# Merged blocks, a moved wait for stored rows, an earlier clearing of the counts table, and scatters given out anew in a graph network of four layers

### Which function is being tuned?

```python
edge_index = jnp.stack([src, dst])
x = x + _L0_gnn_ref(_layernorm(x, axis=-1), L0_gnn_W_neigh, L0_gnn_W_self, L0_gnn_b_self, src, dst)
x = x + _L0_ffn_ref(_layernorm(x, axis=-1)[None], ...)[0]
x = x + _L1_gnn_ref(_layernorm(x, axis=-1), ...)
x = x + _L1_ffn_ref(_layernorm(x, axis=-1)[None], ...)[0]
x = x + _L2_gnn_ref(_layernorm(x, axis=-1), src, dst, edge_weight, ...)
x = x + _L2_ffn_ref(_layernorm(x, axis=-1)[None], ...)[0]
x = x + _L3_gnn_ref(_layernorm(x, axis=-1), ..., edge_index)
x = x + _L3_ffn_ref(_layernorm(x, axis=-1)[None], ...)[0]

# _L0_gnn_ref: mean of the neighbours' rows
neigh_sum = jax.ops.segment_sum(feat[src], dst, num_segments=N_NODES)
h_neigh = (neigh_sum / jnp.maximum(deg, 1.0)[:, None]) @ W_neigh.T
return feat @ W_self.T + b_self + h_neigh

# _L1_gnn_ref: attention over the edges, softmax for each destination
ex = jnp.exp(alpha - amax[dst])
attn = ex / jnp.maximum(denom[dst], 1e-10)
out = jax.ops.segment_sum(h_src * attn[..., None], dst, num_segments=n)

# _L2_gnn_ref: weighted sum over the edges, then two products
agg = jax.ops.segment_sum(edge_val[:, None] * h[edge_col], edge_row, num_segments=N)
out = agg + bias_l + x @ weight_r + bias_r

# _L3_gnn_ref: two convolutions, each a segment_sum over the same edges
# _L3_ffn_ref: one hidden layer, a router, one expert of eight for each node
H = jax.nn.gelu(xf @ W1 + b1, approximate=False)
probs = jax.nn.softmax((H @ Wg + bg) / TEMP, axis=-1)
assign = jnp.argmax(probs, axis=-1)
```

### What does the change do?

Five things are done. (1) The counts table is cleared beside the sums of layer 0, in 55 pieces with the 108 of the weights table, and no longer beside the softmax; the iota that numbers the edge groups moves into the first block. (2) The scatters are given out anew: 13 in the block of neighbours, 66 instead of 36 in the softmax, fewer in the first feed-forward (108 instead of 118 beside its hidden layer), in the attention front (20 instead of 36) and in the second feed-forward. (3) The block that adds the experts' rows in layer 1 is merged into the block of the experts. (4) The two blocks of layer 2's graph sum become one, and its scatters run through. (5) In the last layer the wait for the stored hidden rows moves from the gate block to the routing block; their ring has two places instead of three and lies in the last eighth of the experts' weights, which is loaded in the routing block.

```diff
@@ load_graph, gpsimd
+            nc.gpsimd.iota(g.shares[:, :], [[1, GROUPS], [0, 2]], base=NODES, channel_multiplier=0, allow_small_or_imprecise_dtypes=True).then_inc(numbered, 1)
+            pool.wait_ge(numbered, 1)
@@ layer0_sums, sync
+            no_edges = g.counts.rearrange("(r n) o -> r (n o)", n=BLANK)
+            clears += [(no_edges[k * P:(k + 1) * P, :], zeros[:, 0:BLANK // 2].bitcast(BF16)) for k in range(SRC * CELLS // (BLANK * P))]
...
-                for to, of in clears[2 * c:2 * c + 2]:
+                for to, of in clears[len(clears) * c // NG0:len(clears) * (c + 1) // NG0]:
                     sp.dma_start(to, of).then_inc(zeroed, 16)
-            for to, of in clears[2 * NG0:]:
-                sp.dma_start(to, of).then_inc(zeroed, 16)
             sp.wait_ge(zeroed, 16 * len(clears))
@@ layer0_sums, gpsimd
-            nc.gpsimd.iota(own[:, :], [[1, GROUPS], [0, 2]], base=NODES, channel_multiplier=0, allow_small_or_imprecise_dtypes=True).then_inc(numbered, 1)
@@ layer0_neighbours
+SOON = 13
+        @block.gpsimd
+        def _(pool):
+            place_weights(nc, g, pool, 0, SOON)
@@
-PLACED = (20, 138, 174, 210, 358, 374, 390)
-COUNTED = (97, 302, 336, 348, 374)
+PLACED = (33, 141, 161, 227, 375, 391, 407)
+COUNTED = (112, 300, 336, 348, 370)
@@ layer0_ffn
-                place_weights(nc, g, pool, 0, PLACED[0])
+                place_weights(nc, g, pool, SOON, PLACED[0])
@@ edge_softmax
-        @block.sync
-        def _(sp):
-            sp.wait_ge(blank, 1)
-            for c in range(ST):
-                if c >= LANES:
-                    landed(sp, zeroed, c - LANES)
-                sp.dma_start(g.counts[c * P * CELLS:(c + 1) * P * CELLS, :].rearrange("(p n) o -> p (n o)", p=P), no_edges[:, :]).then_inc(zeroed[c % LANES], 16)
-            for c in range(ST - LANES, ST):
-                landed(sp, zeroed, c)
-
         @block.gpsimd
         def _(pool):
-            nc.gpsimd.memset(no_edges[:, :], 0.0).then_inc(blank, 1)
             nc.gpsimd.iota(dist[:, :], [[-1, P]], base=0, channel_multiplier=1).then_inc(diff, 1)
             place_weights(nc, g, pool, PLACED[2], PLACED[3])
@@ layer1_ffn, experts, sync (and the same adds at the end of its vector part)
+                for s in range(2):
+                    sp.wait_ge(stored[s], 16 * NR * (E // 2))
+                for (lo, hi), piece in zip(pieces, back_in):
+                    sp.dma_start(g.acc[:, lo:hi, :], r.back[lo * P:hi * P, :].rearrange("(t p) d -> p t d", p=P)).then_inc(piece, 16)
...
-        collect_rows(nc, g, "sw", r, 1, [g.acc])
@@ layer3_ffn
+        RING = 2
...
-                RING, HALVES = 3, 2 * ST
-                rows_out = gb("rows_out", [P, RING, H3])
+                rows_out = wd[:, NF - 1, :].rearrange("p (k h) -> p k h", k=RING)
+                experts = of_experts[0:NF - 1] + [(bd, across(a.l3f_bd))]
...
-                    for k in range(RING):
-                        sp.wait_ge(rows_stored[k], 16 * ((ST - 1 - k) // RING + 1))
                     sp.wait_ge(experts_in, 16 * len(experts))
...
-            route(nc, g, "top_route", logits, 1, None, None, r, None, None)
+            def last_of_experts(sp):
+                for k in range(RING):
+                    sp.wait_ge(rows_stored[k], 16 * ((ST - 1 - k) // RING + 1))
+                sp.dma_start(*of_experts[NF - 1]).then_inc(last_in, 16)
+                sp.wait_ge(last_in, 16)
+
+            route(nc, g, "top_route", logits, 1, None, None, r, None, None, meanwhile=last_of_experts)
@@ layer 2, gpsimd of weighted_products (layer2_sums' engines' parts follow in the same block)
-            place_counts(nc, g, pool, COUNTED[0], COUNTED[1])
+            place_counts(nc, g, pool, COUNTED[0], COUNTED[2])
@@ layer 2, tensor, the products that were a block of their own
+            def turn(t):
+                if t >= 4:
+                    pe.wait_ge(placed, t - 3)
+                else:
+                    pe.wait_ge(lifted, 8 + t + 1)
```

More of the change, by code:

```diff
@@ L81, in load_graph @@
         g.x_in = [sem(f"x_in{k}") for k in range(3)]
-        consts, ident0, win = sem("consts"), sem("ident_cleared"), sem("win_ready")
+        consts, ident0, win, numbered = sem("consts"), sem("ident_cleared"), sem("win_ready"), sem("own_numbered")
         win_sum, step = sem("win_sum"), sem("window_step")
@@ L459 @@
 KEYS = 1
+BLANK = 1520
 def layer0_sums(nc, g, a, table, w_self, b_self, inv):
@@ L480, in layer0_sums @@
         zeroed, weights_in, shared = sem("weights_zeroed"), sem("weights_in"), sem("shared")
-        cleared, negated, far, hot, summed, added, rows_in_, row_key, stored, step, numbered, last_seen, lined, spread, ones_cast = (sem(n) for n in (
-            "cleared", "negated", "far", "hot", "tile_summed", "tile_added", "rows_in", "row_key", "stored", "step", "numbered", "last_seen", "lined", "spread", "ones_cast"))
+        cleared, negated, far, hot, summed, added, rows_in_, row_key, stored, step, last_seen, lined, spread, ones_cast = (sem(n) for n in (
+            "cleared", "negated", "far", "hot", "tile_summed", "tile_added", "rows_in", "row_key", "stored", "step", "last_seen", "lined", "spread", "ones_cast"))
         matched, counted, turned, lifted, product, used, done = (sem(n) for n in (
@@ L660, in _ @@
                                     in_groups(g.ps[7][:, 0:ET - 2])[:, :, 1:2].to_broadcast([P, GROUPS - 1, 2]), ALU.is_equal).then_inc(step, 1)
-            dve.wait_ge(numbered, 1)
-            nc.vector.tensor_tensor(own[:, :], own[:, :], dstf[:, :], ALU.subtract).then_inc(step, 1)
+            nc.vector.tensor_tensor(own[:, :], g.shares[:, :], dstf[:, :], ALU.subtract).then_inc(step, 1)
             dve.wait_ge(step, 10)
@@ L1391, in edge_softmax @@
         goes_on = sb("goes_on", [P, 2, P])
-        blank, zeroed = sem("blank"), [sem(f"counts_zeroed{k}") for k in range(LANES)]
-        no_edges = sb("no_edges", [P, CELLS], BF16)
         block = stack.enter_context(nc.Block(g.tag + "edge_softmax"))
@@ L1646, with route @@
     pass
-def route(nc, g, name, logits, picks, capacity, slots, r, src, table, place=None):
+def route(nc, g, name, logits, picks, capacity, slots, r, src, table, place=None, meanwhile=None):
     with ExitStack() as stack:
@@ L1684, in _ @@
         def _(sp):
+            if meanwhile is not None:
+                meanwhile(sp)
             if table is None:
@@ L1872, in put_rows @@
     return nc.gpsimd.indirect_dma_start(r.back, bass.IndirectOffsetOnAxis(ap=r.put[:, t:t + 1].bitcast(U32), axis=0), y, None)
[L1875 to L1915, removed]
 def norm_gate(nc, g, name, wg, pairs, bias, logits, out, zeros, clears, g_cols=None, b_cols=None, start=None, place=None):
@@ L2117, in layer1_ffn @@
             rows, xt, ht, y = sb2("rows", [P, 2, NR, D]), sb2("xt", [P, 2, SLOTS]), sb2("ht", [P, NF, SLOTS]), sb2("y", [P, 2, NR, D])
+            pieces = [(lo, min(lo + 4, NT)) for lo in range(0, NT, 4)]
+            back_in, collected = [sem(f"back_in{c}") for c in range(len(pieces))], sem("collected")
             block = s2.enter_context(nc.Block(g.tag + "experts"))
@@ L2234, in _ @@
                         dve.wait_ge(guarded, NR * e + n + 1)
+                for (lo, hi), piece in zip(pieces, back_in):
+                    dve.wait_ge(piece, 16)
+                    nc.vector.tensor_tensor(g.x[:, lo:hi, :], g.x[:, lo:hi, :], g.acc[:, lo:hi, :], ALU.add).then_inc(collected, 1)
+                dve.wait_ge(collected, len(pieces))
             @block.gpsimd
@@ L2457, in layer3_ffn @@
         r = new_route(nc, g, stack, "top", 1, T3 * P, weighs=True)
+        RING = 2
+        rows_stored, last_in = [nc.alloc_semaphore(g.tag + f"rows_stored{k}") for k in range(RING)], nc.alloc_semaphore(g.tag + "last_in")
         w1, b1, wd, bd = sb("w1", [P, 2, H3]), sb("b1", [P, NF]), sb("wd", [P, NF, E * D]), g.acc[:, :, :].rearrange("p t d -> p (t d)")[:, 0:E * D]
@@ L2476, in layer3_ffn @@
                 block = s2.enter_context(nc.Block(g.tag + "gate"))
-                RING, HALVES = 3, 2 * ST
-                rows_turned, rowed, experts_in, rows_stored = sem("rows_turned"), sem("rowed"), sem("experts_in"), [sem(f"rows_stored{k}") for k in range(RING)]
-                rows_out = gb("rows_out", [P, RING, H3])
-                experts = [(wd[:, f, :].rearrange("p (e h) -> p e h", e=E), a.l3f_wd[:, f * P:(f + 1) * P, :].rearrange("e p h -> p e h")) for f in range(NF)]
-                experts += [(bd, across(a.l3f_bd))]
+                HALVES = 2 * ST
+                rows_turned, rowed, experts_in = sem("rows_turned"), sem("rowed"), sem("experts_in")
+                rows_out = wd[:, NF - 1, :].rearrange("p (k h) -> p k h", k=RING)
+                of_experts = [(wd[:, f, :].rearrange("p (e h) -> p e h", e=E), a.l3f_wd[:, f * P:(f + 1) * P, :].rearrange("e p h -> p e h")) for f in range(NF)]
+                experts = of_experts[0:NF - 1] + [(bd, across(a.l3f_bd))]
                 EARLY = 4
```

(69 more changed lines are left out.)

### Where does the old version spend its time?

One profiled execution on the slowest core, in us unless ns is written; L12 is line 12 of the kernel. 1 busy time (PEld: TensorE's weight loads), 2 busy tenths in 40 slices (PEclk: granted clock), 3 DMA queues, 4 the chain that ended last, 5 costly groups with the idle time before them and its releaser, 6 DMA issues. The chain is left out here.

```text
span 3494.1 us, 49028 instructions
## 1 busy us (share of the span) xinstructions
PE 2924.1 (84%) x15083; PEld 2135.4 (61%) x15109; DVE 2045.6 (59%) x4851; ACT 1156.3 (33%) x2529; POOL 2036.5 (58%) x2061
## 2 busy tenths in 40 slices
PE   4878878896899999439994996999749979899688
PEld 3666666785555555229992664555639955457577
DVE  7666666974788888899995445100254444214432
ACT  4555552332222222339992221000123311104210
POOL 5777774876777777675555774677567722000064
PEclk9999999998999999759997998999869989999889
DMA  6555553102899988826654233654042254436253
GB/s 196 181 185 184 186 187 121 47 1 67 237 268 264 264 261 258 302 99 199 199 164 146 82 129 121 206 155 131 6 159 66 69 192 159 151 99 207 97 172 107
DMA packets 286321, 552.64 MB, mean 158 GB/s; under 512 B 63009, under 2 KB 181734, under 8 KB 285558
## 3 DMA queue, kind: packets, MB, share of 16 engines
q1 hardware_dynamic: 203238, 390.67, 33.6%
q0 software_dynamic: 82832, 158.84, 16.2%
HBM read 375.63 MB, written 174.69 MB: 157 GB/s over the span
## 5 line engine op out<-in xcount | busy, mean ns | idle before, releaser
L162 POOL DMA_INDIRECT edge_weights<-shares,share_cell x416 | 459.3, 1104 | 223.0 <-PE bank L1575 119.3
L153 POOL DMA_INDIRECT edge_counts<-repeats,count_cell x416 | 412.1, 991 | 144.6 <-issue 116.5
L535 POOL DMA_INDIRECT layer_gnn_sum_rows<-xn_rows,src_cols x416 | 414.5, 996 | 126.6 <-issue 112.0
L1249 POOL DMA_INDIRECT layer_gnn_s_rows<-gat_rows,src_cols x416 | 399.1, 959 | 149.2 <-issue 116.4
L1297 PE MATMUL bank<-layer_gnn_h_nodes,layer_gnn_s_onehot_t 128*128 x1664 | 483.4, 413 | 0.9 <-DVE layer_gnn_s_onehot_t L1318 0.2
L599 PE MATMUL bank<-layer_gnn_sum_onehot,layer_gnn_sum_rows 128*128 128x256 f32 x832 | 269.2, 406 | 94.2 <-DMA layer_gnn_sum_rows<-xn_rows,src_cols 85.0
L1297 PEld LDWEIGHTS bank<-layer_gnn_h_nodes,layer_gnn_s_onehot_t 128*128 128x128 f32 x1664 | 282.8, 189 | 79.4 <-issue 3.8
L1307 ACT ACTIVATE layer_gnn_s_enc<-bank 128x256 f32<-128x256 f32 x416 | 159.4, 383 | 412.7 <-PE bank L1290 406.0
L2867 PE MATMUL bank<-layer_gnn_b_weights,xn_nodes 128*128 128x391 f32 x768 | 254.7, 493 | 33.0 <-DMA layer_gnn_b_weights<-edge_weights 33.0
L1574 PE MATMUL bank<-layer_gnn_w_onehot,layer_gnn_w_part 128*128 128x256 f32 x832 | 250.8, 384 | 12.8 <-DVE layer_gnn_w_part L1619 12.2
L736 DVE TENSOR_TENSOR edge_sums_turned<-edge_sums_turned,bank 128x512 f32 x208 | 143.0, 687 | 158.8 <-PE bank L600 155.7
(11 more groups left out here) (651 smaller groups left out, 6136.0 us busy)
## 6 DMA issues: line engine op xcount, KB each, us to landing
kept_rows<-layer_gnn_s_rows SPq DMA_DIRECT2D x104, 512.0 KB, 4.2
layer_gnn_w_rows<-kept_rows SPq DMA_DIRECT2D x104, 512.0 KB, 4.3
edge_weights<-layer_gnn_sum_zeros SPq DMA_DIRECT2D x108, 400.0 KB
layer_gnn_b_weights<-edge_weights SPq DMA_DIRECT2D x54, 782.0 KB, 4.5
layer_gnn_gcn_sum_counts<-edge_counts SPq DMA_DIRECT2D x50, 836.0 KB, 4.5
layer_gnn_s_dst_across<-in_dst_row SPq DMA_DIRECT2D x104, 256.0 KB
edge_counts<-layer_gnn_no_edges SPq DMA_DIRECT2D x25, 836.0 KB, 8.4
layer_ffn_e_w<-in_l1f_w SPq DMA_DIRECT2D x16, 1024.0 KB
```

The costliest lines, as they stand in the source:

```text
L153: nc.gpsimd.indirect_dma_start(g.counts, bass.IndirectOffsetOnAxis(ap=g.cell[:, sent(t):sent(t) + 1].bitcast(U32), axis=0), g.repeats[:, s ...
L162: nc.gpsimd.indirect_dma_start(g.weights, bass.IndirectOffsetOnAxis(ap=g.share_cell[:, sent(t):sent(t) + 1].bitcast(U32), axis=0), g.share ...
L535: nc.gpsimd.indirect_dma_start(rows[:, t % U, :], None, table, bass.IndirectOffsetOnAxis(ap=g.srcc[:, t:t + 1].bitcast(U32), axis=0)).then ...
L1249: nc.gpsimd.indirect_dma_start(rows[:, t % U, :], None, htable, bass.IndirectOffsetOnAxis(ap=g.srcc[:, t:t + 1].bitcast(U32), axis=0)).the ...
```

### How fast was the old version?

| | before |
|---|---|
| median of 3 runs, us | 3500.55 (3499.79 to 3503.44) |
| the profiled execution's own time, us | 3495.86 |
| its span, us | 3494.1 |
| PE busy | 2924.1 us (84%) |
| DVE busy | 2045.6 us (59%) |
| POOL busy | 2036.5 us (58%) |
| ACT busy | 1156.3 us (33%) |
| granted TensorE clock, mean | 0.932 |

### What was predicted before the run?

The kernel was taken as a chain of stages behind barriers, each moved piece worth what its stage waits for last. Terms +20 - 9 + 3 - 8 - 0.4 - 10 - 3, about -7, gave 3493 us, between 3472 and 3514.

### What happened to the run time?

The kernel now needs 0.59% less time.

| | before | after |
|---|---|---|
| median, us | 3501.46 (3499.79 to 3503.44) | 3480.74 (3480.11 to 3485.48) |
| ratio | | 0.9941, 95% interval 0.9928 to 0.9953 |
| the profiled execution's own time, us | 3495.86 | 3485.48 |
| its span, us | 3494.1 | 3483.3 |

The kernel became 20.7 us faster. The two profiled executions stand closer, 10.8 us apart in span: the one of before lies 5 us under its median, the one of after 5 us above. So the traces say where time went, and how much in all is said by the medians.

A forecast was written before the change was run, and what follows sets the result against it.

The forecast's parts named there:

- The softmax grows by 20 us: Edge softmax: 30 more scatters at 1.26 us take 38 us, GpSimd ends near 1565, stage 20 us longer.
- the 6 us that were to be saved with the clearing and its memset: Edge softmax: some 6 us saved on GpSimd as the clearing and its memset leave, counted within the stage's plus 20.
- Two merged blocks bring 8 us together: Two block handovers vanish, and in the layer-two merge TensorE runs on while banks are evicted: together minus 8 us.
- the 2.27 us: Cost taken for one handover of blocks, two of which vanish with the merges.
- The moved wait brings 9 us: Last layer's gate: with the wait for stored rows moved into the routing block, about 9 us go.
- the ring of two costs 3: Last layer's gate: a ring of two instead of three may stall VectorE, plus 3 us.
- The attention front and the first feed-forward give 10 us: Sixteen and ten fewer scatters there, worth 20 and 13 us at most; counted as 10 without a row for the stages' ends.
- The iota gives 2.4 us: The iota leaves GpSimd's path ahead of the gathers, a gain of 2.4 us.
- the clearing beside layer 0's sums costs 2: Counts clearing beside the gathers may give back 2 us of the gain from moving the iota.
- Layer 2's routing gives 3 us: Layer-two routing: four fewer scatters, minus 3 us.

### Why was the prediction right?

The forecast was 3493 us, faster by 7, with a range from 3472 to 3514; the measured 3480.74 us lies inside it and on the forecast side. The stages that would grow and shrink were named rightly. Three terms were clearly too small, the softmax on the losing side (by 11 us), the merges and the front on the gaining side (by 12 and 4), so that the errors cancelled in part; the time inside the range owes something to that.

The main cause of the outcome is that two blocks no longer wait at their end for something that the next one didn't need, a third has fewer scatters to wait for, and one stage got a new such wait. Merging the two blocks of layer 2's graph sum alone made the kernel before 16.5 us faster (ratio 0.9955), and moving the wait for the stored rows alone 10.8 us (0.9972). The attention front, with 20 scatters instead of 36, fell by 13.5 us in the trace, and went back to 59.8 us when 36 stood there again. The 66 scatters in the softmax took 26 to 29 us back: with 30 of them given to the weighted sum the kernel after took 3451.52 us (0.9868 of the kernel before).

1. *The softmax grows by 20 us, as GpSimd's 66 scatters outlast VectorE.* The step was right, the size was 31.1 us in the trace and 26 to 29 in the timed run with 36 scatters there. Two things were missed, and with them the sum comes out. GpSimd's part of a block ends with a DRAIN instruction that outlasts its last scatter: 5.7 us lay between that scatter's end at 1561.4 and the next stage at 1567.1, though it had landed by about 1562.6, and the sum had ended with the scatter. And the 6 us that were to be saved with the clearing and its memset were not: with the clearing put back the softmax grew by 0.7 us, because without the memset VectorE's comparisons of 3.6 us hold two scatters instead of one.
2. *Two merged blocks bring 8 us together.* They brought 20.2 in the trace, 15.9 in layer 2's graph sum and 4.3 in layer 1's experts. The term was mis-sized because it priced a handover and an overlap on TensorE, and no row for the end of that block had been read; the 2.27 us were VectorE's idle time before the softmax, where SyncE's part of the block before ended last. What held the first block of the graph sum open was GpSimd: its last count scatter started 5 us after TensorE's last product, and the drain behind it ended 7.8 us after that scatter. With eight scatters moved out and the blocks left apart, TensorE's gap fell from 14.34 to 1.95 us. In layer 1 the traces show the same drain, 5.1 us long after all rows had landed, alone between the two blocks before (2149.3 to 2154.4) and beside the loads and adds of the rows in the merged block; no run has that merge alone.
3. *The moved wait brings 9 us, the ring of two costs 3.* The first was 10.4 us in the trace. The second was nothing: the gate's arithmetic kept its 149 us in the kernel after and in the kernel with that part alone.
4. *The attention front and the first feed-forward give 10 us.* The front gave 13.5 of it: before, VectorE idled 16.54 us at its end beside GpSimd's 3.93, so its scatters and their drain were what it waited for. The feed-forward gave 0.5, although GpSimd ends that stage too (its last scatter ended 3.4 us after VectorE's last instruction before, 2.1 us after): each scatter there waits for a step of the hidden layer's products, so the last ones come when the products do, ten fewer or not.
5. *The iota gives 2.4 us, the clearing beside layer 0's sums costs 2.* Together they cost 4.9 us between the two profiled executions, but less on the whole: with both as in the change the stage lasted 552.6 to 556.4 us in three kernels (mean 554.1), with both as before 550.8 to 553.1 in four (mean 551.8), so some 2 us. With the iota moved and the clearing back beside the softmax it lasted 547.2 us in its one profiled execution, 5 to 9 us less than with the clearing there and 4 to 6 less than with the iota there; so both terms had the right sign and look too small, but one execution doesn't size them. In whole times the clearing's place made no difference that the intervals show (0.9943 against 0.9941).
6. *Layer 2's routing gives 3 us.* It gave 3.1. The experts behind it, which now have those four scatters beside them, lasted 1.5 us more, which is not apart from what they vary by in kernels that leave them alone.

The differences of all stages, with the short ones, add to the 10.8 us between the two profiled spans, and the medians differ by 20.7. Stages that the change doesn't touch vary by a few us from one profiled execution to the next (edge scores 558.4 to 562.3, layer 3's graph sum 303.4 to 306.6; the block of neighbours took 24.5 us at a granted clock of 1.00 and 26.2 at 0.93, with 13 scatters beside it or none); which stages make up the other 10 us is not shown.

On the scatter that lasts as long as the scan: the Trainium skill, page SBUF — State Buffer, section "SBUF: two separate sides", says that VectorE and GpSimd share one pair of SBUF ports as an exclusive lock and that GpSimd can't write the descriptors of its DMAs while VectorE holds it. The trace agrees in kind, with 7.00 us beside a scan of 7.09. It names two-port modes as what blocks descriptors and says of VectorE instructions with two inputs in SBUF that they lock only against GpSimd's reads; here two-input scans and comparisons hold a scatter, whose list of cells lies in SBUF, and which of the two locks it is no run here shows. Among one-input instructions both cases occur: a TENSOR_SCALAR of 2.01 us had a scatter of 2.09 beside it, reciprocals of 3.34 us left scatters at 0.95 to 1.17.

### What carries over to other kernels?

When a list of DMAs off the critical path is spread over blocks, what a block costs is the larger of its own work and the list with what follows the list's last entry, here a drain that ended 3 to 8 us behind it: look in each block for the engine that idles least before the barrier, and give the rest of the list to the block where that engine has room (here the weighted sum took 30 more scatters for 1.3 us). Before a barrier goes or stays, read what held it open, the sequencers' instructions on its line included, which a timeline of the engines leaves out; its own price was about 1 us here, the waits hidden in it 10 to 12. And an instruction of GpSimd that becomes earlier can cost more than it saves, if it then meets VectorE: with 13 scatters taken from ahead of them, GpSimd's adds in the first feed-forward started some 17 us sooner and met VectorE's normalization and products, and that stage took 13 us more.

### What did the runs show of the hardware?

- Between two blocks 0.3 to 1.3 us passed from the last engine's work to the next block's first instruction, where neither a DMA nor GpSimd's drain was waited for (0.3 at the softmax's end before, 0.7 at the last gate's end after).
- Where GpSimd's indirect DMAs came last, the DRAIN at the end of its part set the start of the next block: 2.8 to 8.3 us after the end of the last one (3.7 in the attention front before, 5.7 in the softmax after, 8.1 in layer 2's graph sum before), though scatters landed 2.1 us after their issue in the median there. At the end of layer 1's experts before, the wait for the landed rows was over at 2149.1 and the drain still took 5.1 us.
- VectorE and GpSimd hold each other up in both directions: a scatter takes 7.00 us instead of 0.96 beside a scan of VectorE, and beside GpSimd's adds VectorE's product with two inputs takes 0.93 us instead of 0.41, its normalization of 14 tiles 10.13 instead of 4.70.
- Clearing 21 MB more beside 416 gathers raised the DMA share from 0.57 to 0.66, and GpSimd's time in issuing these gathers to 419.4 to 422.7 us, from 414.3 to 416.2 without; the mean granted clock in that stage was 0.95 to 0.96 with these writes and 0.97 to 0.98 without.
- In the kernel after with its scatters given out as before, TensorE was idle 8.98 us in the first feed-forward; its granted clock was 0.50 for the next 14.5 us, and rounds of transposes and copies took 1.27 us instead of 1.02.
